# A convolution gate and attention kernel whose opening turns are written out as straight programs

### What is the reference?

```python
# gates
y = conv1d(mean(x, (2, 3)), w_c)                  # over the channels
yc = sigmoid(x * y)
sa = sigmoid(conv2d([mean_c(yc), max_c(yc)], w_s)) # 5 x 5, 2 -> 1
x = yc * sa + x
# attention
xn = groupnorm(x, 32 groups) * gn_w + gn_b
q, k, v = split(qkv_w @ xn + qkv_b)               # 4 heads of 16
attn = softmax(q^T k / 4)                         # 256 x 256 for each head and image
out = x + proj_w @ (attn v) + proj_b
```

### What was edited?

The turns before turn 3 are no longer peeled off the common code: each engine has a straight list of operations with its waits, in an order of its own, and the tables `aside` and `beginning` go. The loop from turn 3 on stays, with counts of semaphores shifted. Within the opening, these differ besides the order:

- Pair 0 is split in two halves, each on its own bank. The keys' first part goes out to `parts_dram` and is read back broadcast; ten transfers fill its rows in place of twelve.
- The rows of maxima of pairs 0, 1 and 2 are issued by ScalarE and not by SyncE.
- x is loaded in seven blocks (the block of pairs 4 to 7 is halved); the spatial convolution of pairs 2 to 15 is done in three chunks and not two; the last chunk's sigmoid is an Exp on ScalarE followed by an addition and a reciprocal on VectorE.
- The steps of pair 0's group norm but for the power go to VectorE.
- The filling matmuls (`keep_busy`) stand at other places.

```diff
-BLOCKS = ((0, 1), (1, 2), (2, 4), (4, 8), (8, 12), (12, 16))
+BLOCKS = ((0, 1), (1, 2), (2, 4), (4, 6), (6, 8), (8, 12), (12, 16))
...
-            peeled(range(-AHEAD, LOOP_FROM))
...
 # SyncE
-            sp.wait_ge(p1_ready, 1)
-            direct(sp, 0, range(SLOTS))
-            sp.wait_ge(split_step, 3)
-            direct(sp, 2, (2,))
-            gate_write(sp, 0, 2 * GROUP, 4 * GROUP, GROUP)
+            sp.wait_ge(first0_ready, 2)
+            part_write(0, 0)
+            direct(sp, 0, slice(0, 3 * HD, 3), qs, 0)
+            direct(sp, 0, slice(3 * HD, 4 * HD), qs, 0)
+            direct(sp, 0, slice(5 * HD, 6 * HD), qs, 0)
+            sp.wait_ge(middle0_ready, 2)
+            direct(sp, 1, slice(4 * HD, 5 * HD), ks, 1)
+            sp.wait_ge(parts_out[0], 16)
+            stack(ks, 1, 0, 3, 0, part=0)
+            sp.wait_ge(p1_ready, 1)
+            part_write(0, 1)
+            sp.wait_ge(last0_ready, 2)
+            direct(sp, 2, slice(2, 3 * HD, 3), qs, 0)
+            direct(sp, 2, slice(5 * HD, 6 * HD), ks, 1)
...
 # ScalarE
+            act.wait_ge(mt_ready, 1)
+            maxima_row(0)
+            act.wait_ge(mrow_ready, 1)
+            row_of_maxima(act, 0, 0)
...
 # TensorE
+            pe.wait_ge(maps_done, 12)
+            pe.wait_ge(yc_ready, 12)
+            transposes(6)
+            keep_busy(1, bank[7])
+            pe.wait_ge(yc_ready, 14)
+            transposes(7)
+            pe.wait_ge(gn_stat, 8)
+            group_stats()
+            pe.wait_ge(stack_in[0], 160)
+            scores(0, 0)
+            scores(0, 1)
+            keep_busy(2, bank[7])
+            pe.wait_ge(xn_ready, 3)
+            queries_keys(2 % RING, 0)
+            queries_keys(2 % RING, 1)
+            pe.wait_ge(max_done, 1)
+            scores(0, 2)
+            pe.wait_ge(max_done, 2)
+            scores(0, 3)
+            transposes(8)
...
+            pe.wait_ge(maps_done, 18)
+            chunk_conv(2)
+            pe.wait_ge(max_done, 8)
+            pe.wait_ge(vs_ready, 1)
+            maxima_t(0)
+            pe.wait_ge(stack_in[1], 96)
+            scores(1, 0)
...
```

More of the change, by code:

```diff
@@ L198, in pipeline, with gate_write, late_gate_write, gate_read @@
             peeled(range(LOOP_TO, PAIRS + BEHIND))
[L200 to L218, removed]
+        def gate_write(eng):
+            eng.dma_start(gate_dram[2 * GROUP:4 * GROUP, :], gate_s[0:2 * GROUP, 1, :]).then_inc(gate_out[0], 16)
+        def late_gate_write(eng):
+            eng.dma_start(gate_dram[4 * GROUP:IMAGES, :], gate_s[0:4 * GROUP, 0, :]).then_inc(gate_out[1], 16)
+        def gate_read(eng, g, a):
+            src = gate_dram[2 * g * GROUP:2 * (g + 1) * GROUP, :].rearrange("(q i) n -> i q n", i=2)[a]
+            eng.dma_start(gate[C * a:C * (a + 1), g * GROUP:(g + 1) * GROUP, :],
+                          src.unsqueeze(0).broadcast_to([C, GROUP, N])).then_inc(gate_in if g == 1 else late_gate_in, 16)
+        def direct(eng, part, image_rows, tile, g):
+            eng.dma_start(tile[image_rows, 0, :, :, :].rearrange("p h a n -> p h (a n)"),
+                          parts[C * g:C * (g + 1), 0, part, :]).then_inc(stack_in[0], 16)
+        def row_of_maxima(eng, k, r):
+            eng.dma_start(qs[KQ:KQ + 1, r, :, :, :].rearrange("p h a (t n) -> p (h a t) n", t=TILES),
+                          maxrow[:, r, :]).then_inc(mrow_in, 16)
         block = ctx.enter_context(nc.Block())
@@ new lines, in _, with stack @@
+            load_x(6)
+            def stack(tile, g, first, count, r, part=None):
+                rows = slice(first * HD, (first + count) * HD)
+                if part is None:
+                    src = parts_dram[r, 0:count, g, :, :].rearrange("s d n -> d s n")
+                else:
+                    src = parts_dram[r, part, g, :, :].unsqueeze(1).broadcast_to([HD, count, HEADS * 2 * N])
+                sp.dma_start(tile[rows, r, :, :, :].rearrange("p h a n -> p (h a n)"), src).then_inc(stack_in[r], 16)
@@ new lines, in _ @@
+            sp.wait_ge(split_step, 3)
+            part_write(2, 1)
+            stack(qs, 0, 5, 1, 1)
+            sp.wait_ge(gate_out[0], 16)
+            gate_read(sp, 1, 0)
+            gate_read(sp, 1, 1)
+            sp.wait_ge(parts_out[1], 16)
+            stack(qs, 0, 3, 2, 1)
+            stack(ks, 1, 3, 2, 1, part=1)
+            sp.wait_ge(parts_out[2], 16)
+            stack(qs, 0, 0, 3, 1)
+            stack(ks, 1, 5, 1, 1, part=2)
+            sp.wait_ge(p1_ready, 2)
+            part_write(0, 2)
@@ new lines, in _ @@
+            sp.wait_ge(split_step, 5)
+            part_write(1, 2)
+            sp.wait_ge(split_step, 6)
+            part_write(2, 2)
+            sp.wait_ge(parts_out[0], 48)
+            stack(ks, 1, 0, 3, 2, part=0)
+            stack(qs, 0, 5, 1, 2)
+            sp.wait_ge(parts_out[1], 32)
+            stack(qs, 0, 3, 2, 2)
+            stack(ks, 1, 3, 2, 2, part=1)
+            sp.wait_ge(parts_out[2], 32)
+            stack(qs, 0, 0, 3, 2)
+            stack(ks, 1, 5, 1, 2, part=2)
+            sp.wait_ge(p1_ready, 3)
@@ new lines, in _ @@
+            part_write(0, 3)
+            sp.wait_ge(split_step, 8)
+            part_write(1, 3)
+            sp.wait_ge(split_step, 9)
+            part_write(2, 3)
+            sp.wait_ge(parts_out[0], 64)
+            stack(ks, 1, 0, 3, 3, part=0)
+            stack(qs, 0, 5, 1, 3)
+            sp.wait_ge(gate_ready, 5)
+            late_gate_write(sp)
+            sp.wait_ge(parts_out[1], 48)
+            stack(qs, 0, 3, 2, 3)
+            stack(ks, 1, 3, 2, 3, part=1)
+            sp.wait_ge(parts_out[2], 48)
@@ new lines, in _ @@
+            stack(qs, 0, 0, 3, 3)
+            sp.wait_ge(p1_ready, 4)
+            part_write(0, 0)
+            stack(ks, 1, 5, 1, 3, part=2)
+            sp.wait_ge(split_step, 11)
+            part_write(1, 0)
+            sp.wait_ge(gate_out[1], 16)
+            gate_read(sp, 2, 0)
+            sp.wait_ge(split_step, 12)
+            part_write(2, 0)
+            gate_read(sp, 2, 1)
+            sp.wait_ge(parts_out[0], 80)
+            stack(ks, 1, 0, 3, 0, part=0)
+            stack(qs, 0, 5, 1, 0)
@@ new lines, in _ @@
+            sp.wait_ge(parts_out[1], 64)
+            stack(qs, 0, 3, 2, 0)
+            stack(ks, 1, 3, 2, 0, part=1)
+            sp.wait_ge(parts_out[2], 64)
+            stack(qs, 0, 0, 3, 0)
+            stack(ks, 1, 5, 1, 0, part=2)
+            sp.wait_ge(p1_ready, 5)
+            part_write(0, 1)
+            sp.wait_ge(late_gate_in, 32)
+            gate_read(sp, 3, 0)
+            sp.wait_ge(split_step, 14)
+            part_write(1, 1)
+            gate_read(sp, 3, 1)
+            sp.wait_ge(split_step, 15)
@@ L284, in turn @@
[L284 to L289, removed]
+                    row_of_maxima(sp, k, slot(0))
+                if has(2):
+                    wait(sp, parts_out[1], 16 * (k + 2))
+                    stack(qs, 0, 3, 2, slot(2))
+                    stack(ks, 1, 3, 2, slot(2), part=1)
+                    wait(sp, parts_out[2], 16 * (k + 2))
+                    stack(qs, 0, 0, 3, slot(2))
+                    stack(ks, 1, 5, 1, slot(2), part=2)
@@ L328, in turn @@
                     nc.gpsimd.tensor_tensor(at(xall, k - 3), yo[:, slot(-3), :], at(xall, k - 3), ALU.add).then_inc(out_ready, 1)
[L330 to L337, removed]
+                if has(5):
+                    wait(pool, late_gate_in, lap(-3) * 32)
+                    gated(k + 5)
+                    wait(pool, u_ready, k + 6)
+                    residual(k + 5)
@@ L346, in turn @@
[L346 to L352, removed]
+                    shift_square()
+                    eps_variance()
+                    wait(pool, sq_ready, k + 4)
+                    wait(pool, posvar_ready, k + 4)
@@ new lines, in _ @@
+            dve.wait_ge(yt_ready, 8)
+            map_max(7)
+            map_mean(7)
+            dve.wait_ge(s_ready, 1)
+            dve.wait_ge(negmax_zero, 1)
+            maximum(0, 0)
+            dve.wait_ge(s_ready, 2)
+            maximum(0, 1)
+            dve.wait_ge(gn_shift, 3)
+            group_moments()
+            dve.wait_ge(s_ready, 3)
+            maximum(0, 2)
+            dve.wait_ge(s_ready, 4)
+            maximum(0, 3)
+            dve.wait_ge(s_ready, 5)
+            maximum(0, 4)
@@ new lines, in _ @@
+            dve.wait_ge(s_ready, 6)
+            maximum(0, 5)
+            map_max(8)
+            map_mean(8)
+            dve.wait_ge(s_ready, 7)
+            maximum(0, 6)
+            dve.wait_ge(s_ready, 8)
+            maximum(0, 7)
+            dve.wait_ge(s_ready, 9)
+            maximum(1, 0)
+            dve.wait_ge(x1_ready, 5)
+            stats(4)
+            dve.wait_ge(s_ready, 10)
+            maximum(1, 1)
+            dve.wait_ge(s_ready, 11)
+            maximum(1, 2)
+            dve.wait_ge(gn_stat, 9)
@@ new lines, in _ @@
+            aggregate()
+            dve.wait_ge(s_ready, 12)
+            maximum(1, 3)
```

(230 more changed lines are left out.)

875 lines of the change are left out of this document (626 added, 249 removed).

### What does the profiler show before the change?

How to read it: one execution, slowest core, us unless ns; L and a number is a source line. 1 busy time by engine, 2 the same in 40 slices (tenths; PEclk the granted TensorE clock), 3 DMA queues, 4 the chain that set the end, 5 groups by cost and what they waited for, 6 DMA issues and landing times.

```text
span 182.6 us, 4762 instructions
## 1 busy us (share of the span) xinstructions
PE 163.2 (89%) x1508; PEld 107.3 (59%) x1511; DVE 136.5 (75%) x280; ACT 121.6 (67%) x254; POOL 106.3 (58%) x206
## 2 busy tenths in 40 slices
PE   6988829999685999999999999999999999998791
PEld 3778428776451857666675766767575754553220
DVE  1567663677661889898998989899897978876433
ACT  3552343455682679887987988798797965758730
POOL 8926072681977267888888778888858350101110
PEclk9999955899997899999999999999999999999967
DMA  5940487516189544555464564564646465110001
GB/s 138 336 149 0 100 105 224 153 59 176 63 196 232 151 134 130 173 164 187 130 204 148 162 201 148 169 183 163 173 132 186 139 203 148 36 32 30 29 0 57
DMA packets 19296, 25.31 MB, mean 139 GB/s; under 512 B 3568, under 2 KB 16400, under 8 KB 19280
## 3 DMA queue, kind: packets, MB, share of 16 engines
q1 hardware_dynamic: 18560, 24.62, 46.2%
q10 hardware_dynamic: 720, 0.48, 1.6%
HBM read 16.22 MB, written 8.02 MB: 133 GB/s over the span
## 4 chain that ended last, share of the span: by engine, by line
PE 77%; DVE 5%; ACT 4%; POOL 4%; issue 3%; DMA 2%; ACTq 2%; SPq 2%; POOLq 0%
PE bank L794 17%; PE quad L768 16%; PE quad L780 14%; PE bank L805 7%; PE bank L824 5%; PE quad L662 5%; PE bank L815 4%; PE bank L640 2%; DMA qs<-maxrow 2%; PE bank L674 2%; ACT pt L448 2%; ACTq L217 2%; DVE negmax L608 2%; PE bank L838 1%; POOL rest L355 1%
## 5 line engine op out<-in xcount | busy, mean ns | idle before, releaser
L608 DVE TENSOR_REDUCE negmax<-quad 128x2 bf16<-128x512 f32 x128 | 83.4, 678 | 21.1 <-PE quad L768 19.4
L448 ACT ACTIVATE pt<-quad 128x512 f32<-128x512 f32 x128 | 72.8, 594 | 23.2 <-PE quad L780 23.2
L780 PE MATMUL quad<-qs,ks 97*128 97x256 bf16 x256 | 49.4, 275 | 6.7 <-ACT pt L448 3.5
L768 PE MATMUL quad<-ks,qs 96*128 96x256 bf16 x256 | 50.5, 279 | 1.2 <-DVE negmax L608 0.4
L794 PE MATMUL bank<-pt,vs 128*32 128x256 f32 x512 | 35.8, 399 | 0.0
L768 PEld LDWEIGHTS quad<-ks,qs 96*128 96x128 bf16 x256 | 21.9, 101 | 22.3 <-DVE negmax L608 13.1
L780 PEld LDWEIGHTS quad<-qs,ks 97*128 97x128 bf16 x256 | 23.8, 98 | 14.7 <-ACT pt L448 6.3
L328 POOL TENSOR_TENSOR xall<-yo,xall 128x256 f32 (+1 forms) x15 | 11.0, 731 | 31.7 <-ACT yo L472 31.7
L794 PEld LDWEIGHTS bank<-pt,vs 128*32 128x32 f32 x512 | 15.1, 112 | 12.9 <-ACT pt L448 3.3
L355 POOL TENSOR_TENSOR rest<-z,parts 128x512 f32<-128x512 f32 x15 | 17.3, 1156 | 8.0 <-issue 5.9
L805 PE MATMUL bank<-xn,wall 128*128 128x256 f32 x64 | 19.9, 397 | 0.0
(11 more groups left out here) (66 smaller groups left out, 207.7 us busy)
## 6 DMA issues: line engine op xcount, KB each, us to landing
parts_dram<-parts SPq DMA_DIRECT2D x45, 128.0 KB, 2.0
ks<-parts_dram SPq DMA_DIRECT2D x15, 192.0 KB, 3.0
qs<-parts_dram SPq DMA_DIRECT2D x15, 192.0 KB, 3.2
out<-xall SPq DMA_DIRECT2D x16, 128.0 KB, 2.1
qs<-parts_dram SPq DMA_DIRECT2D x15, 128.0 KB, 2.7
ks<-parts_dram SPq DMA_DIRECT2D x15, 128.0 KB, 2.8
xall<-x SPq DMA_DIRECT2D x3, 512.0 KB, 6.0
gate<-gate_dram SPq DMA_DIRECT2D x6, 256.0 KB, 4.1
```

The costliest lines, as they stand in the source:

```text
L448: nc.scalar.activation(pt[:, (u + LEAD) % UNITS, :, :].rearrange("p t n -> p (t n)"), st_bank[u % 2][:, :], ACT.Exp, scale=SCALE).then_inc ...
L608: nc.vector.tensor_reduce(negmax[:, slot(1), column:column + TILES], s_bank[u % 2][:, :].rearrange("p (t n) -> p t n", t=TILES), AX.X, ALU ...
L768: mm = pe.matmul(s_bank[u % 2][:, t * N:(t + 1) * N], qs[0:KQ, slot(1), h, a, t * P:(t + 1) * P], ks[0:KQ, slot(1), h, a, :], start=True, ...
L780: mm = pe.matmul(st_bank[u % 2][:, t * N:(t + 1) * N], ks[0:KQ + 1, slot(d), h, a, t * P:(t + 1) * P], qs[0:KQ + 1, slot(d), h, a, :], sta ...
```

### What were the times without the change?

| | us |
|---|---|
| median of 3 runs | 184.43 (183.47 to 184.57) |
| profiled execution | 184.61, span 182.6 |
| TensorE busy (matmul) | 163.2 |
| VectorE / ScalarE / GpSimd busy | 136.5 / 121.6 / 106.3 |

### What happened to the run time?

Run time went down by 5.1%.

| | before | changed |
|---|---|---|
| median of 5 runs | 184.43 us (183.47 to 185.91) | 174.54 us (173.87 to 177.14) |
| ratio, 95% interval | 1 | 0.9493 (0.9438 to 0.9547) |
| span of the profiled execution | 182.6 | 175.0 |

The ratio is 9.4 us of 184.4. Executions of one kernel scatter by several microseconds, and the ratios here compare only those within 1.5% of the fastest of each kernel. The profiled execution of the changed kernel took 177.14 us, more than its median: TensorE's mean granted clock was 0.58 from 14.5 to 22.6 us in it, and 1.00 from 22.6 us on.

A forecast was written before the change was run, and what follows sets the result against it. TensorE was taken to bound the kernel after about 60 us, so only an earlier loop start gains. Terms of 7.3 us less 0.7 and perhaps 0.7 gave net 6 us: 184.4 to 178.5 us, range 174.5 to 183.5.

The forecast's parts named there:

- The sum, 6 us of gain: In the opening: gains of 7.3 us, less 0.7 for warm-up matmuls and perhaps 0.7 for new small waits, net 6 us.
- The loop stays and TensorE bounds it: After about 60 us: TensorE busy 30.00 of 30 us, 7.95 us per image pair; only an earlier loop start can gain.
- The wait of 3.0 us for a row of maxima goes: In the opening: TensorE's 3.04 us idle goes when ScalarE's queue, not SyncE's behind stack loads, issues the row; about 3.0 us.
- The map transposes leave the stretch from the first scores to the maxima of pair 0: Three transpose groups move ahead of pair 0's first scores, a later one goes in: 8.5 us for 11.25, gaining 2.8.
- the low clock: Between pair 0's scores: some float32 transposes run at low clock, named within the 11.25 us stretch without a separate gain.
- The first scores start 1.5 us earlier: Pair 0's path: ten transfers instead of twelve and a split in halves, less one part's memory round trip; 1.5 us earlier.
- About three more warm-up matmuls cost 0.7 us: In the opening: about three more filling matmuls of 0.22 us each on TensorE, costing 0.7 us.
- new small waits another 0.7: In the opening: new small waits from the fixed order of operations, costing perhaps 0.7 us.

### Why the time fell by more than was predicted

The main cause is that the way from the first scores of pair 0 to the loop takes 34.53 us instead of 42.10. By the profiles this gives 7.57 of the 9.4 us gained, and first scores that start 1.75 us earlier, where the clock holds, give most of the rest. On that way three things changed for TensorE:

- Half clock. It cost about 4.3 us before, an estimate from mean granted clocks of 0.77 over 11.25 us and 0.86 over 12.33 us, and nothing after, at 1.00 throughout.
- Idle time. It fell from 5.32 to 3.11 us.
- Work. The remaining 1.0 us is work that now lies elsewhere.

In the kernel before, TensorE stood idle ahead of the first scores and fell to half clock (7.84 of 11.50 us busy at a mean granted clock of 0.55 from 22.5 to 34 us), and GpSimd, ScalarE and SyncE, which run their programs in order, held finished work back behind steps that were not ready.

No single part that was tried brings this about. Put into the kernel before, the rows of maxima on ScalarE's queue gained 0.5%, the map work moved up 0.5% and more filling matmuls 1.1%, none clear of zero, and the rows, some fills and a moved convolution together 1.0%. The whole change gained 5.1%. The halves of pair 0, the seven blocks, the three chunks of the convolution, the group-norm steps on VectorE and the order on GpSimd were never run alone. So that it takes the order as a whole, and not one of these, is argued and not shown. What runs do show is the share of the clock within the changed order, 3.6 us, told below.

The prediction was 178.5 us, with 174.5 to 183.5; 174.54 was measured, at the very edge of that range. The direction was right, and so was that all of it lies ahead of the loop. The sum, 6 us of gain, was 3.4 to 4 us short. That the range still holds the result is partly luck: the wait that was to go stayed in part, one gain came from the clock and not from the cause that was given, and turn 0 had no term.

- **The loop stays and TensorE bounds it.** Right: 94.96 us before and 95.36 after, between the maxima of pairs 3 and 15, with TensorE busy for 29.69 us of the 30 from 70 to 100 us after the change.
- **The wait of 3.0 us for a row of maxima goes, since another queue issues it.** Wrong in size. In the changed kernel TensorE still waits 1.51 us for one of these rows: ScalarE issues it at once, but the 4 KB took 5.25 us to land, in a stretch where the transfer engines were 89% busy. With the issue alone moved in the kernel before, the wait fell to 0.8 us and the stretch between the maxima of pairs 1 and 2 by 3.27, of which the next one took 1.19 back, and the time fell by some 0.9 us (ratio 0.995, 0.9888 to 1.0013). With the issue alone moved back in the changed kernel, the way to the loop grew by 0.4 to 0.7 us. The Trainium skill, "DMA: Bandwidth & Descriptors", section "Issuing engines are not separate DMA queues", says that starting transfers from several engines only saves time on the sequencer that starts them; this trace agrees, as a row started from ScalarE took 5.25 us to land and the late row of the kernel before, started from SyncE, 4.16.
- **The map transposes leave the stretch from the first scores to the maxima of pair 0, in which the row maxima wait, and 2.8 us are gained.** The stretch fell by 3.63 us, from 11.25 to 7.62, but mostly for another reason than the one given. With these transposes put back the changed kernel took 3.6 us more (0.969 against 0.9493 of the time before). With them put back and TensorE given filling matmuls ahead of the first scores, in the places they had left, it took 174.81 us, the same as the change, and the stretch 8.17 us. So it is mostly the clock, and the transposes in the way cost about 0.5 us. In the profile with the transposes put back and no fills, TensorE was busy for 0.32 of the last 2.90 us ahead of the first scores, and the granted clock was 0.50 for 5.9 us behind them; in the kernel before, it averaged 0.77 over the stretch. The prediction named the low clock and gave it no price. The Trainium skill, "TensorE: Matmul & The Clock Gate", section "What's actually happening", says that "the default state is throttled, and activity releases the throttle"; these runs agree, with 11.17 us for the stretch at a mean granted clock of 0.72 and 8.17 us at 1.00.
- **The first scores start 1.5 us earlier.** In the kernel before they started at 28.34 us. They started at 29.16 us in the profile of the change, 0.8 later than before, and at 26.59 us, 1.75 earlier, in a run with the same opening whose clock did not fall from 14.5 to 22.6 us. Right only where the clock holds.
- **About three more warm-up matmuls cost 0.7 us, new small waits another 0.7.** The first is too high, though the programs have five more of them in the opening (24 for 19) and not three: with all 15 that stand behind the first scores taken out, the way to the loop was only 0.47 to 0.73 us shorter. The second is too low: between the maxima of pairs 2 and 3 TensorE now idles for 1.96 us, where it had no idle time before, 1.51 of them for the row of maxima.
- **What the sum left out: turn 0, the stretch from the maxima of pair 0 to those of pair 1.** It fell from 10.58 to 6.79 us and had no term. All variants with the old order need 10.6 to 12.0 us for it, at a granted clock of 1.00 too, and all with the new one 6.8 to 8.0, also with the maps or the rows put back. Of the 3.79 us, 2.25 are busy time of TensorE (8.73 us before, 6.48 after, both at a clock of 1.00), chiefly the last map transposes and the last chunk of the convolution, which the change puts ahead of the maxima of pair 0. The other 1.54 us are idle time, and the longest wait in it is one of 1.21 us for ScalarE's exponentials (`pt`). The kernel before, on TensorE and on ScalarE (start, duration, line, operation, idle before and what ended it):

```profile
40.14 1.05 PE L662 MATMUL quad<-con,ycall 128*128 128x130 f32 x8
...
42.05 1.42 PE L674 MATMUL bank<-con,maps 128*16 128x256 f32 x8 [0.19 <-DVE maps L493]
...
49.07 0.39 PE L780 MATMUL quad<-qs,ks 97*128 97x256 bf16 x2 [1.21 <-ACT pt L448]
```

```profile
47.93 0.60 ACT L440 ACTIVATE xn<-xall,gnb,gna 128x256 f32<-128x256 f32 x1 [1.65 <-POOL gnb L365]
48.44 1.66 ACT L448 ACTIVATE pt<-quad 128x512 f32<-128x512 f32 x3
```

ScalarE in turn waited 1.65 us for the group norm of pair 4 (`gnb`) from GpSimd, with the exponentials behind it in its program. GpSimd before the change:

```profile
44.67 0.19 POOL L341 TENSOR_TENSOR sq<-gmv 128x1 f32<-128x1 f32 x1 [3.70 <-DVE gmv L561]
...
45.94 1.15 POOL L355 TENSOR_TENSOR rest<-z,parts 128x512 f32<-128x512 f32 x1
...
48.56 1.16 POOL L370 TENSOR_TENSOR parts<-rest,parts 128x512 bf16<-128x512 f32 x1
```

and after it:

```profile
40.35 1.15 POOL L420 TENSOR_TENSOR rest<-z,parts 128x512 f32<-128x512 f32 x1 [1.17 <-ACT z L657]
41.46 0.19 POOL L402 TENSOR_TENSOR posvar<-eps,gmv 128x1 f32<-128x1 f32 x1
...
44.27 1.16 POOL L426 TENSOR_TENSOR parts<-rest,parts 128x512 bf16<-128x512 f32 x1
```

The split of pair 3 into bfloat16 parts (the 128x512 operations) could start at about 41.6 us in the kernel before, when ScalarE had written `z32` (`z` in the lines), but GpSimd's program put the group norm of pair 4 ahead of it and waited 3.70 us for that. The last part was done at 49.7 us; SyncE, waiting for it, had the row of pair 1 behind it. That row was ready at 50.7 us and started at 52.7, and TensorE waited for it until 57 us. In the changed program the split goes first and is done at 45.4 us. So the stall reaches TensorE twice, in turn 0 by way of ScalarE and in the stretch behind it by way of SyncE. This is read from the traces; no run took the stall alone, so its share stays open.

The last 1.25 us between the profiles are not the change's: behind the maxima of pair 15 the kernel before took 17.2 us in its profile, at a mean granted clock of 0.74 in the last 7, and the changed one 15.95. Of four variants of the kernel before, all with that part unchanged, three took 15.9 us there in their profiles and one 17.2.

### What carries over to other kernels?

A wait at the start of a pipeline of engines that run in order was not worth its length here. Removing it alone moved the wait on: one cut from 3.04 to 0.8 us brought 0.9 us, not clear of zero. A rearrangement of all programs gained more than the visible waits, 7.57 us on a way with 5.32 us of idle time.

Price TensorE's clock as its own term. Work, or filling matmuls, in an idle stretch ahead of dense work was worth 3.6 us in the changed order, whichever of the two it was. In the old order more filling matmuls brought nothing clear, and idle time grew from 5.32 to 6.89 us. Before judging a placement, put filling matmuls in the place of the work, so that order and clock are told apart. Compare TensorE's busy time of a stretch as well as its waits: most of what turn 0 gained was work that had moved out of it.

### What did the runs show of the hardware?

The record of the granted clock can miss half speed. In one execution of the changed kernel it reads 1.00 from 5 to 22 us, while a group of eight transposes takes twice as long there as later, as at half speed:

```profile
17.61 2.10 PE L1249 MATMUL quad<-con,ycall 128*128 128x130 f32 x8
...
23.03 1.06 PE L1249 MATMUL quad<-con,ycall 128*128 128x130 f32 x8
```

How long half speed lasts differs between executions of one opening: the first scores of the changed kernel started at 26.59, 29.16 and 31.78 us in three profiles (the first without the filling matmuls that come later).

Small transfers were not fast ones: the rows of maxima of 4 KB took 1.7 to 5.2 us to land in the changed kernel.
